# Block 0's scatter between two gathers, and block 1's turn ahead of block 4's gather, in the GpSimd program of an attention and MoE layer

**Profiler page.** How to read it: one execution, slowest core, us unless ns; L and a number is a source line. 1 busy time by engine, 2 the same in 40 slices (tenths; PEclk the granted TensorE clock), 3 DMA queues, 4 the chain that set the end, 5 groups by cost and what they waited for, 6 DMA issues and landing times.

```text
span 399.8 us, 9072 instructions
## 1 busy us (share of the span) xinstructions
PE 374.4 (94%) x3230; PEld 340.2 (85%) x3231; DVE 274.2 (69%) x610; ACT 206.5 (52%) x436; POOL 149.7 (37%) x139
## 2 busy tenths in 40 slices
PE   6999999999999899859999999999999999999990
PEld 6767777787786789759999999999999999999980
DVE  4799888898798879744776756844684774574430
ACT  3765787787665442234635445444654634643340
POOL 4000000000001512375665665655565564765553
PEclk9999999999999999988999999999999999999995
DMA  5911012310420231042383282383047355343342
GB/s 179 355 39 55 2 57 83 123 53 26 142 94 7 81 84 31 18 69 46 53 218 61 47 224 48 55 225 61 20 71 206 49 130 136 48 64 59 48 63 22
DMA packets 31277, 34.51 MB, mean 86 GB/s; under 512 B 7302, under 2 KB 25424, under 8 KB 31248
## 3 DMA queue, kind: packets, MB, share of 16 engines
q0 software_dynamic: 9792, 13.12, 19.6%
q1 hardware_dynamic: 19472, 19.93, 15.0%
q10 hardware_dynamic: 1984, 1.08, 0.9%
HBM read 23.06 MB, written 11.80 MB: 87 GB/s over the span
## 4 chain that ended last, share of the span: by engine, by line
PE 83%; DVE 5%; issue 4%; ACT 3%; POOL 2%; POOLq 1%; DVEq 0%; ACTq 0%
PE pS L1286 7%; PE pVY L1322 6%; PE pS L1287 6%; PE pS L1288 6%; PE pQG L1286 5%; PE pQG L1287 5%; PE pVY L1324 5%; PE pQG L1288 5%; PE pVY L1323 5%; PE pS L1374 4%; PE pVY L1235 3%; PE pX L1309 2%; PE pQG L1240 2%; PE pO L1442 2%; PE pX L1477 2%
## 5 line engine op out<-in xcount | busy, mean ns | idle before, releaser
L368 POOL DMA_INDIRECT out_dram<-ybuf,idx_s x48 | 80.6, 1680 | 61.0 <-ACT ybuf L619 49.7
L339 POOL DMA_INDIRECT xg<-token_rows,idx_g x54 | 56.7, 1049 | 61.9 <-DVE idx_g L841 41.2
L1322 PE MATMUL pVY<-whi,hhi 128*128 128x256 f32 x192 | 57.2, 298 | 4.2 <-ACT ybuf L619 4.2
L1286 PE MATMUL pS<-xhi,whi 128*128 128x256 f32 x192 | 57.1, 298 | 1.2 <-DVE xlo L851 0.8
L609 ACT ACTIVATE hhi<-masked 128x512 fp32r<-128x512 f32 x49 | 30.9, 630 | 50.6 <-DVE masked L871 49.2
L1287 PE MATMUL pS<-xlo,whi 128*128 128x256 f32 x192 | 54.7, 285 | 0.0
L1288 PE MATMUL pS<-xhi,wlo 128*128 128x256 f32 x192 | 54.6, 284 | 0.0
L1323 PE MATMUL pVY<-wlo,hhi 128*128 128x256 f32 x192 | 54.6, 284 | 0.0
L1324 PE MATMUL pVY<-whi,hlo 128*128 128x256 f32 x192 | 54.6, 284 | 0.0
L1286 PE MATMUL pQG<-xhi,whi 128*128 128x256 f32 x188 | 53.0, 282 | 0.0
L1287 PE MATMUL pQG<-xlo,whi 128*128 128x256 f32 x188 | 52.9, 282 | 0.0
(11 more groups left out here) (303 smaller groups left out, 923.9 us busy)
## 6 DMA issues: line engine op xcount, KB each, us to landing
raw<-in_L_ffn_gate_w_dram SPq DMA_DIRECT2D x8, 512.0 KB, 3.9
raw<-in_L_ffn_up_w_dram SPq DMA_DIRECT2D x8, 512.0 KB, 5.2
raw<-in_L_ffn_down_w_dram SPq DMA_DIRECT2D x8, 512.0 KB, 6.1
out_dram<-x SPq DMA_DIRECT2D x7, 256.0 KB, 2.1
token_rows<-x2n SPq DMA_DIRECT2D x7, 256.0 KB, 2.2
xs<-in_L_attn_x_dram SPq DMA_DIRECT2D x2, 768.0 KB, 7.2
token_rows<-zrow SPq DMA_DIRECT2D x7, 132.0 KB, 6.9
xg<-token_rows,idx_g POOLq DMA_INDIRECT x54, 2.9
```

What stands on the lines that cost most here:

```text
L339: e.indirect_dma_start(out=xg[:, u, :], out_offset=None, in_=rows[:, :], in_offset=bass.IndirectOffsetOnAxis(ap=idx_g[:, u:u + 1], axis=0) ...
L368: e.indirect_dma_start(out=sums[:, :], out_offset=bass.IndirectOffsetOnAxis(ap=idx_s[:, u:u + 1], axis=0), in_=ybuf[:, u * D:(u + 1) * D], ...
L1286: e.matmul(out_c, whi[q][:, w], x_hi[:, x], start=(k == 0), stop=False)
L1322: e.matmul(y, hhi[h][:, x], whi[q][:, w], start=opens, stop=False, skip_group_check=True)
```

**Starting point.**

| what | value |
|---|---|
| median of 3 runs | 401.12 us (400.80 to 401.16) |
| the profiled execution: its time, its span | 401.95 us, 399.8 us |
| TensorE (PE) busy | 374.4 us, 94% |
| VectorE (DVE) busy | 274.2 us, 69% |
| ScalarE (ACT) busy | 206.5 us, 52% |
| GpSimd (POOL) busy | 149.7 us, 37% |
| scatter issues (L368), 48 | 1.68 us each |
| gather issues (L339), 54 | 1.05 us each, median 2.9 us from issue to landing |
| from the end of block 1's ybuf (176.59) to the start of its scatter (177.50) | 0.91 us |
| TensorE's wait before 139.26, granted clock from 138 to 140 | 1.49 us, 1.00 |

**Reference program.**

```python
x = hidden_states.reshape(-1, h)
probs = jax.nn.softmax(x @ router_w.T, axis=-1)
w = _top_p_weights(probs, TOP_P)          # experts kept up to a summed probability of 0.9
out = jnp.zeros_like(x)
for e in range(n_exp):                    # 8 experts, inner width 512
    g = jax.nn.silu(x @ gate_w[e].T)
    u = x @ up_w[e].T
    y = g * u @ down_w[e].T
    out = out + y * w[:, e:e + 1]
```

**Change tried.** GpSimd's scatter of block 0 moves ahead of the gather of block 3. The wait for a landed scatter and the turn that follows it leave `scatter` and stand in the program: for block 1 ahead of block 4's gather, for blocks from 2 on behind the gather, as before. Block 1's gather and scatter leave the loop, which starts at 2.

```diff
-            def scatter(b, first=False):
-                if not first:
-                    e.wait_ge(S["scattered"], 32 * b)
-                    e.sem_inc(S["scatter_turn"], 1)
+            def scatter(b):
                 e.wait_ge(S["idx_s_d"], b + 1)
                 e.wait_ge(S["y_tile_d"], b + 1)
                 e.sem_inc(S["turn_pool"], 1)
...
             gather(2)
+            scatter(0)
             gather(3)
-            scatter(0, first=True)
+            e.wait_ge(S["scattered"], 32)
+            e.sem_inc(S["scatter_turn"], 1)
+            gather(1 + AHEAD)
+            scatter(1)
             e.wait_ge(S["starts_d"], 1)
             last_block = e.value_load(starts[0:1, E + 1:E + 2], min_val=MINB * E - 1, max_val=MAXB * E - 1)
-            with e.Fori(1, last_block) as b:
+            with e.Fori(2, last_block) as b:
                 gather(b + AHEAD)
+                e.wait_ge(S["scattered"], 32 * b)
+                e.sem_inc(S["scatter_turn"], 1)
                 scatter(b)
```

**Predicted.** TensorE was taken as busy through the whole expert stage but for one 4.17 us hole, followed by half clock. Terms: 1.95 + 2.7 - 0.4 = 4.3 us gained, giving 396.8 us, range 395.8 to 399.5 us.

**Outcome.** Run time went down by 0.71%.

The changed kernel takes 398.05 us (median of 4 runs, 397.55 to 398.38) against 400.96 us for the kernel before on the same chip (4 runs, 400.35 to 401.16). The ratio is 0.9929, with a 95% interval from 0.9912 to 0.9946: about 2.9 us faster. The forecast was 396.8 us, with a range of 395.8 to 399.5.

The account below looks back on a forecast made before the run.

Parts of the forecast that it names:

- the turn would come near 169.5: On GpSimd, block 1's turn comes near 169.5, not 175.6, after block 0's earlier scatter and block 3's gather.
- the wait shrink to about 2.2 us, worth 1.95 us: TensorE's 4.17 us hole before 176.65 shrinks to about 2.2 us; TensorE resumes near 174.7, gaining 1.95 us.
- the old turn was late because it stood behind block 0's scatter and block 4's gather: ScalarE's copy of idx_s waited until 175.66 for block 1's turn, given only behind block 0's scatter and block 4's gather.
- block 3's gather behind the scatter would be hardly moved: Block 3's gather, started at 166.03 for want of its indices, moves only 0 to 0.6 us.
- The feared case: Block 3's gather, queued behind the scatter, lands about 4 us later, near 175.2; TensorE resumes at 178.6, time about 403 us.
- a wait of 2.2 us keeps full clock: TensorE's clock stays full after the shortened hole, three in four; with half clock kept, the time is about 399.2 us.
- full clock is worth 2.7 us: After TensorE's hole, 6.2 us at 0.213 us per matmul would run at 0.119 us instead, saving 2.7 us.
- a new wait: About 0.4 us of the gain comes back as a wait for block 3's xlo.
- nothing later waits for GpSimd, so the sum reaches the end: Nothing later waits for GpSimd, so the summed gain of 4.3 us reaches the kernel's end: 396.8 us.

**Why the forecast held in direction and range, and where it missed.**

The main cause of the measured gain: block 0's scatter is issued about 7.6 us earlier (at 162.7 instead of 169.7, in a trace that runs 0.6 us late from its first 12 us on, in unchanged code), so it has landed before ScalarE needs its turn, GpSimd's signal that the buffer ybuf may be overwritten with block 1's result. TensorE's wait for that result falls from 4.2 to 2.2 us, and the half clock that followed the wait is gone in the traced executions. Two kernels that each kept one part show it: with the early scatter and the turn still behind block 4's gather the kernel took 398.2 us, with the turn moved and the scatter late 401.3 us, against 400.9 us before.

- **Forecast: the turn would come near 169.5 and the wait shrink to about 2.2 us, worth 1.95 us.** Right. The turn came at 169.1 and 168.8 in two traces of the changed kernel, some 5 us before ScalarE was ready to use it, and the wait was 2.21 us in both. Beside the kernel before with its wait filled by idle matmuls, which has the late turn but full clock, TensorE resumed 1.90 us earlier and the span was 1.9 us shorter.
- **Forecast: the old turn was late because it stood behind block 0's scatter and block 4's gather.** Half right. With the turn ahead of that gather it still came at 175.4, as before, since the scatter issued at 171.6 took 3.8 us to land. In the kernel before, the gather cost nothing. The chain of waits had led through the gather's issue, which was only under way at the same time. The number of the forecast was not touched, since the change moved both; that is luck, for moving the turn alone, which the same reading would have recommended, gained nothing.
- **Forecast: block 3's gather behind the scatter would be hardly moved.** Right: it started at 166.65 where the common offset of 0.6 us alone would give 166.6. The feared case, a landing 4 us later and 403 us, did not come: the scatter fitted into time in which GpSimd had been idle, waiting for indices.
- **Forecast, three in four: a wait of 2.2 us keeps full clock.** Right in what was traced: the granted clock was 1.00 behind it in all three traces with the early scatter. Whether it holds in every execution is not shown. Of 23 runs with the early scatter, 15 had a mean clock of 0.990 to 0.992 and took 397.4 to 398.5 us; the other 8 had 0.986 to 0.989 and took 398.7 to 400.3 us, and none of these was traced. The Trainium skill, in "TensorE: Matmul & The Clock Gate" (Part 1), says that the throttled rate is the default and activity releases it. The traces agree: behind 4.2 us of idle time the clock was 0.50, and with nearly the same time filled by idle matmuls (3.96 us) it was 1.00.
- **Forecast: full clock is worth 2.7 us, less 0.4 us of a new wait.** This is the term that missed. It was right for the one execution it was read from: with the wait filled by idle matmuls, the stretch from TensorE's last transposes ahead of the wait to a matmul behind block 3's first products took 9.57 us against 11.95 us in that execution, 2.38 us less. But that execution was an unusual one. Its half clock lasted until 182.8, and its mean clock was 0.980, as in 3 of 31 further runs; 20 of them had 0.987 or 0.988, and a trace of such a run shows a half clock of 3.4 us. At 0.213 us instead of 0.119 us a matmul that costs 3.4 x (1 - 0.119/0.213) = 1.5 us. Net of the new wait, the same stretch of work took 10.77 us in that trace against 9.57 us with the wait filled, so the term is 1.2 us; by the medians the filled wait gained 1.3 us.
- **Forecast: nothing later waits for GpSimd, so the sum reaches the end.** Right: from one and the same matmul (at 179.5 to 183.8 us) to the end, the kernel before, the one with the filled wait and the changed one took 216.0 to 216.2 us.

The sum with that term is 1.9 + 1.2 = 3.1 us. 2.9 us was measured, with all four changed runs in the group of high mean clock; a repeat on another chip measured 2.3 us, with 5 of 9 runs in the group of lower clock. So the gain depends on how often each group comes. One more thing the change may do isn't explained: of 61 further runs of the kernel before 13 took 402.9 us or more, and of the 23 with the early scatter none took more than 400.3 us. The profiled execution had given its own warning: it took 401.95 us where the three timed runs took 400.80 to 401.16, and the forecast subtracted the gain of the slow one from the median of the others.

**What to carry to other kernels.**

When a semaphore is given behind two waits in one program, compute when each would have been met (issue plus landing time) before blaming the instruction that the chain of waits shows. A producer's release that needs a DMA to land is moved by issuing that DMA sooner, above all into idle time of its engine. And when a profiled execution is slower than the timed runs, look for a term in it that varies, such as a stretch at half clock, and size that term from the trace of an ordinary run. The mean clock of the runs tells which run is ordinary, but it also counts time behind the last matmul, where the clock costs nothing.

**What the runs showed of the hardware that was not expected.**

- The same wait of 4.2 us of TensorE was followed by 3.4 us of half clock in one execution of the kernel before and by 6.2 us in another, and by 2.9 us in one of the kernel with only the turn moved. In the first it set in 0.6 us after TensorE had resumed: two matmuls behind the wait still took 0.28 us each. In the other two it had set in by 176.5 us, while TensorE still stood idle.
- A semaphore that stands behind an indirect DMA in GpSimd's program was given before that DMA's issue was over: with the turn behind block 4's gather it came at 173.8, while the first issue of that gather ran from 173.20 to 174.14 and the second started at 174.44.
- One call of a 128-column matmul on full float32 data appears as two instructions, 0.115 us apart: 28 calls took 6.42 us, where 3.4 had been expected.
